# A causal mask seeded into PSUM by ScalarE instead of a mask matmul, and a later place for the projection weight's signs

**Trace summary.** How to read it: one execution, slowest core, us unless ns; L and a number is a source line. 1 busy time by engine, 2 the same in 40 slices (tenths; PEclk the granted TensorE clock), 3 DMA queues, 4 the chain that set the end, 5 groups by cost and what they waited for, 6 DMA issues and landing times.

```text
span 150.8 us, 3362 instructions
## 1 busy us (share of the span) xinstructions
PE 141.2 (94%) x1311; PEld 110.6 (73%) x1317; DVE 106.8 (71%) x228; ACT 82.4 (55%) x177; POOL 60.3 (40%) x85
## 2 busy tenths in 40 slices
PE   7999998999999998899887999998999899999992
PEld 6659998998868877777876877885475766644481
DVE  0189825736678999799999999957988999420131
ACT  3202333348895978968797775744598744410000
POOL 7800000059500345333332707993567994330000
DMA  5799999539400000000000000000000000011112
GB/s 181 225 418 417 410 372 423 219 69 431 205 0 4 0 7 0 4 0 4 0 7 0 0 0 2 4 0 0 0 4 0 0 2 0 4 70 70 70 70 70
DMA packets 3903, 14.18 MB, mean 94 GB/s; under 512 B 560, under 2 KB 816, under 8 KB 3504
## 3 DMA queue, kind: packets, MB, share of 16 engines
q1 hardware_dynamic: 3888, 13.98, 24.2%
HBM read 12.67 MB, written 1.31 MB: 93 GB/s over the span
## 4 chain that ended last, share of the span: by engine, by line
PE 67%; DVE 21%; ACT 7%; issue 2%; POOL 1%; DVEq 0%; POOLq 0%
PE bank L944 45%; PE o_ps L944 17%; DVE e L756 4%; DVE mx L753 4%; DVE ssum L761 3%; ACT qt L513 2%; PE bank L1072 2%; PE bank L1088 1%; DVE kt L734 1%; DVE squ L903 1%; DVE ms L769 1%; DVE v L737 1%; DVE sinv L762 1%; PE o_ps L964 1%; DVE ztl L802 1%
## 5 line engine op out<-in xcount | busy, mean ns | idle before, releaser
L447 POOL TENSOR_TENSOR gl<-squ,gh 128x384 f16<-128x384 f32 (+1 forms) x20 | 18.8, 956 | 11.7 <-ACT gh L581 11.7
L944 PE MATMUL bank<-zth,qfc 128*128 128x256 f16 (+2 forms) x84 | 22.2, 293 | 1.1 <-DVE ztl L802 1.0
L944 PE MATMUL bank<-ztl,qfc 128*128 128x256 f16 (+2 forms) x84 | 22.3, 293 | 0.0
L944 PE MATMUL o_ps<-qproj,gh 128*128 128x512 f16 (+1 forms) x60 | 19.6, 344 | 0.0
L944 PE MATMUL o_ps<-qproj,gl 128*128 128x512 f16 (+1 forms) x60 | 19.5, 344 | 0.0
L944 PE MATMUL bank<-wc,wqkv_s 128*128 128x129 f32 x160 | 19.3, 274 | 0.0
L944 PEld LDWEIGHTS bank<-wc,wqkv_s 128*128 128x128 f32 x160 | 18.7, 191 | 0.6 <-issue 0.5
L392 POOL TENSOR_TENSOR e<-e,ratio 128x240 f32<-128x240 f32 (+1 forms) x11 | 6.3, 576 | 29.6 <-DVE ratio L763 29.6
L640 ACT ACTIVATE rel<-bank 128x384 f32<-128x384 f32 (+1 forms) x20 | 8.7, 435 | 10.5 <-PE bank L944 10.5
L492 ACT ACTIVATE mt<-bank 128x258 f32<-128x258 f32 x10 | 3.9, 388 | 18.3 <-PE bank L944 18.3
L944 PE MATMUL bank<-kt,qt 64*60 64x60 f32 (+1 forms) x352 | 11.7, 217 | 1.5 <-issue 0.8
(11 more groups left out here) (150 smaller groups left out, 342.3 us busy)
## 6 DMA issues: line engine op xcount, KB each, us to landing
wqkv_s<-wqkv SPq DMA_DIRECT2D x10, 512.0 KB, 10.5
fc_raw<-w_fc SPq DMA_DIRECT2D x4, 640.0 KB, 8.4
proj_raw<-w_proj SPq DMA_DIRECT2D x2, 1280.0 KB, 7.6
wo_s<-wo SPq DMA_DIRECT2D x1, 1024.0 KB, 16.5
out<-orow SPq DMA_DIRECT2D x4, 256.0 KB, 2.0
pt_wcol<-xw SPq DMA_DIRECT2D x1, 576.0 KB, 3.7
wpos<-w_pos SPq DMA_DIRECT2D x1, 258.0 KB, 2.7
b_b<-b SPq DMA_DIRECT2D x1, 256.0 KB, 6.5
```

The costliest lines, as they stand in the source:

```text
L447: pool.tensor_tensor(gl[:, c, t0 * P:t1 * P], squ[k % 3][:, 0:(t1 - t0) * P], gh[:, c, t0 * P:t1 * P], ALU.subtract).then_inc(gl_rdy, 1)
L944: return pe.matmul(o, l, r, start=start, stop=stop, skip_group_check=True)
```

**Starting point.**

| what | before |
|---|---|
| median of 3 runs | 152.15 us (151.87 to 152.55) |
| the profiled execution: its own time, its span | 152.61 us, 150.8 us |
| PE, DVE, ACT, POOL busy | 141.2, 106.8, 82.4, 60.3 us |
| mean granted clock of TensorE | 1.0 of full speed |
| chain that ended last | PE 67%, DVE 21%, ACT 7% |
| exponentials of the 11 groups | first at 46.77 us, last at 76.75 us |
| DVE row maxima waiting for PE, 46 to 84 us | 1.9 us in 3 waits |
| ACT exponentials waiting for DVE, 46 to 84 us | 5.5 us in 6 waits |
| ACT Sign of a 128x1280 chunk | 1.27 us |

**Reference program.**

```python
h = patches @ W.T + b
# attention on layernorm(h)
scores = einsum('bhqd,bhkd->bhqk', q, k) / sqrt(dh)         # 16 maps per sequence
causal = triu(full((s, s), -inf), 1)
attn = softmax(scores + causal[None, None], axis=-1)
attn = attn[:, :nh] - attn[:, nh:] * lmbda
o = rms_normalised(einsum('bhqk,bhkd->bhqd', attn, v)) * (1 - L_INIT)
h = h + o @ wo.T
# feed-forward on layernorm(h)
def ternarize_weight(w):
    abs_mean = maximum(mean(abs(w)), 1e-05)
    return abs_mean * (sign(w) where abs(w) > 0.7 * abs_mean, else 0)
h = h + square(relu(layernorm(h) @ ternarize_weight(w_fc).T)) @ ternarize_weight(w_proj).T
```

**Change tried.** From group 2 on, ScalarE copies the mask into the score bank (a "seed") as soon as VectorE has read the bank's previous scores, ahead of that group's exponential, and signals it with a semaphore of its own; TensorE waits for the seed, skips the mask matmul and accumulates the scores onto what is in the bank. Groups 0 and 1 keep the mask matmul. The projection weight's Sign and Abs go by pairs of chunks (1024 columns instead of 512): two pairs in groups 3 to 6, two behind the attention, the fifth around the last transposition of the first feed-forward half.

```diff
@@ -75,6 +75,7 @@
 FC_POOL = (1, 2)
 FC_DVE = {1: 3, 3: 4}
 PROJ_DVE = {k + 7: k for k in range(HC)}
+PROJ_ACT = {3: 0, 4: 0, 5: 1, 6: 1}
 QK_ORDER = [c for j in range(NPAIR) for c in (j, NPAIR + j)]
 
 
@@ -243,6 +244,7 @@
         ring_mm, pads_rdy = sem("ring_mm"), sem("pads_rdy")
         q_ev = sem("q_ev")
         kv_ev = sem("kv_ev")
+        seed_rdy = sem("seed_rdy")
         s_mm, d_rdy, e_rdy, rat_rdy, a_rdy = sem("s_mm"), sem("d_rdy"), sem("e_rdy"), sem("rat_rdy"), sem("a_rdy")
         at_mm, at_rdy, av_mm, on_rdy = sem("at_mm"), sem("at_rdy"), sem("av_mm"), sem("on_rdy")
         ms_rdy, msq_rdy, root_rdy, rms_rdy, on2_rdy = (sem("ms_rdy"), sem("msq_rdy"), sem("root_rdy"), sem("rms_rdy"),
@@ -478,14 +480,16 @@
                 act.wait_ge(sign_rdy, k + 1)
                 act.activation(fc_raw[:, k, :], fc_raw[:, k, :], ACT.Abs, accum_out=part[:, 0, k:k + 1]).then_inc(abs_rdy, 1)
 
-            def sign_proj(c):
-                act.wait_ge(ld_proj[c // 5], 16)
-                act.activation(qproj[:, c, :], proj_raw[:, c, :], ACT.Sign).then_inc(sgnp_rdy, 1)
-
-            def abs_proj(c):
-                act.wait_ge(sgnp_rdy, c + 1)
-                act.activation(proj_raw[:, c, :], proj_raw[:, c, :], ACT.Abs,
-                               accum_out=part[:, 1, c:c + 1]).then_inc(abs_rdy, 1)
+            def sign_proj(p):
+                if p in (0, 2):
+                    act.wait_ge(ld_proj[p // 2], 16)
+                act.activation(qproj[:, 2 * p:2 * p + 2, :], proj_raw[:, 2 * p:2 * p + 2, :],
+                               ACT.Sign).then_inc(sgnp_rdy, 1)
+
+            def abs_proj(p):
+                act.wait_ge(sgnp_rdy, p + 1)
+                act.activation(proj_raw[:, 2 * p:2 * p + 2, :], proj_raw[:, 2 * p:2 * p + 2, :], ACT.Abs,
+                               accum_out=part[:, 1, p:p + 1]).then_inc(abs_rdy, 1)
 
             for f in range(NPC):
                 act.wait_ge(fold_mm, f + 1)
@@ -529,6 +533,10 @@
 
             def exps(g):
                 act.wait_ge(d_rdy, g + 1)
+                if g + 2 < NG:
+                    n = live(g + 2)
+                    act.activation(s_acc[g % 2].rearrange("p (c k) -> p c k", k=GP)[:, :, 0:n], mask[:, :, 0:n],
+                                   ACT.Copy).then_inc(seed_rdy, 1)
                 eg = e[g % 3][:, :, 0:live(g)]
                 act.activation(eg, eg, ACT.Exp, scale=rq8[:, g:g + 1]).then_inc(e_rdy, 1)
 
@@ -597,31 +605,26 @@
                     abs_fc(3)
                 if g == 3:
                     act.wait_ge(*evacuated(n_first - 1))
-                if 3 <= g < 9:
-                    sign_proj(g - 3)
-                    abs_proj(g - 3)
+                if g in PROJ_ACT:
+                    sign_proj(PROJ_ACT[g]) if g % 2 else abs_proj(PROJ_ACT[g])
             rms_root(0)
             output(3)
-            sign_proj(6)
             scale_keys(4)
             o_transposed(0)
             o_transposed(1)
             rms_root(1)
             output(4)
-            abs_proj(6)
-            sign_proj(7)
+            sign_proj(2)
             scale_keys(5)
             o_transposed(2)
-            abs_proj(7)
+            abs_proj(2)
             output(5)
-            sign_proj(8)
+            sign_proj(3)
             rms_root(2)
             o_transposed(3)
-            abs_proj(8)
-            sign_proj(9)
+            abs_proj(3)
             o_transposed(4)
             z_root(0)
-            abs_proj(9)
             z_row(0)
             z_row(1)
             o_transposed(5)
@@ -629,7 +632,9 @@
             z_hi(0)
             z_hi(1)
             z_row(2)
+            sign_proj(4)
             z_hi(2)
+            abs_proj(4)
             for k in range(2 * HC):
                 half, c = divmod(k, HC)
                 n_tok = (FFN_TILES[half][1] - FFN_TILES[half][0]) * P
@@ -919,8 +924,8 @@
                     z_vars(2)
                 if k == 2:
                     z_factors(2)
-                    dve.wait_ge(abs_rdy, KD + HC)
-                    dve.tensor_reduce(psm[:, 1:2], part[:, 1, :], AX.X, ALU.add).then_inc(ab_rdy, 1)
+                    dve.wait_ge(abs_rdy, KD + HC // 2)
+                    dve.tensor_reduce(psm[:, 1:2], part[:, 1, 0:HC // 2], AX.X, ALU.add).then_inc(ab_rdy, 1)
                 if k == 6:
                     threshold(1, abs_acc[1])
                 if k in (6, 8):
@@ -1028,8 +1033,9 @@
                     pe.wait_ge(q_ev, nq)
                     pe.wait_ge(kv_ev, u + 1 - nq)
                 if g >= 2:
-                    pe.wait_ge(d_rdy, g - 1)
-                mm(s_acc[g % 2], ident_b[:, :], mask[:, :, :].rearrange("p c k -> p (c k)"), True, False)
+                    pe.wait_ge(seed_rdy, g - 1)
+                else:
+                    mm(s_acc[g % 2], ident_b[:, :], mask[:, :, :].rearrange("p c k -> p (c k)"), True, False)
                 n = live(g)
                 t = slice(g * GTOK, g * GTOK + n)
                 for c in range(NPAIR):
```

**Predicted.** VectorE was taken to set the pace from 46 to 77 us. Copies 3.0 us, less idle time 1.2, lighter projection work 0.6, small gaps 0.15 and a mask matmul 0.3, gave plus 0.75 us: 152.9 us, range 151.9 to 154.1 us.

**After the run.** Slower: a run takes 0.92% more time than it did.

The kernel takes 153.38 us (median of 6 runs, 152.78 to 153.93) against 152.11 us before (6 runs, 151.87 to 152.55): 1.27 us more, ratio 1.0092 with a 95% interval of 1.0067 to 1.0117 (the quotient of the two medians, 1.0083, lies within it).

The account below looks back on a forecast made before the run.

Parts of the forecast that it names:

- VectorE sets the pace from 46 to 77 us: Between 46 and 77 us VectorE works nearly back to back; the critical chain passes through ScalarE at one place.
- A mask copy takes 0.5 us of ScalarE: Copies of 480 columns ahead of the exponentials: 0.5 us each, six before the last query evacuation, 3.0 us.
- The lighter Sign and Abs work in groups 3 and 4: ScalarE in the fourth and fifth groups: about 1.0 us of projection work against 1.3 us, giving back some 0.6 us.
- ScalarE's idle time ahead of two exponentials: ScalarE's idle 0.79 and 0.42 us before two exponentials was to absorb 1.2 us of the added copies.
- Smaller gaps: Small gaps ahead of the last query evacuation were to give back 0.15 us.
- The mask matmul that is gone ahead of group 6's scores: TensorE ahead of the seventh group's scores: minus 0.3 us; the other removed matmuls do not count.
- Behind group 6 nothing makes up for the delay: Afterwards VectorE has no slack up to the last softmax groups, so the delay stays; moved signs cost nothing.
- The sum, 0.75 us: Whole kernel: evacuation about 1.05 us later, scores 0.75 us later, so plus 0.75 us; slower had chance 0.45.
- The way to not slower: With copies of 0.35 us the backlog vanishes in idle time and the dropped mask matmul shows: 151.9 us.

**Why the kernel is slower, and where the prediction was off.**

The main cause: the mask copies for groups 2 to 7 take 3.01 us of ScalarE ahead of its last query evacuation (its copy of projected queries out of their bank), for which group 6's scores wait; these scores came 1.11 us later, and that delay stays to the end. Counted from group 0's subtraction, group 6's row maximum began after 18.42 us instead of 17.31 us, and what follows took 87.35 us instead of 87.41 us. With the copies for groups 8 to 10 alone, behind that evacuation, the row maximum began after 17.18 us and the kernel took 151.69 us, against 151.84 us for the kernel before on that chip; with the copies for groups 2 to 7 alone it began after 18.41 us and the kernel took 153.04 us. The 1.11 us of the traces are 0.7% of the time and lie within the interval of the measured ratio, 1.0092 (1.0067 to 1.0117).

Along the chain that ended last, the 1.11 us come in three steps. The copies for groups 2 and 3 make earlier query evacuations late, TensorE and then VectorE wait, and the chain enters ScalarE 0.69 us later, with group 4's subtraction. From there to the last query evacuation ScalarE takes 4.54 us instead of 3.81 us, 0.73 us more: the copies for groups 6 and 7 hold it up by 1.00 us, and the lighter Sign and Abs work gives 0.25 us back. The mask matmul that is gone takes off 0.31 us. By this trace, the copies for groups 4 and 5 end in idle time and stand in no part of the chain; no run leaves out these two alone.

Point by point:

- *VectorE sets the pace from 46 to 77 us, and the chain crosses over to ScalarE at one place, up to the last query evacuation.* Right for the kernel before and for that crossing: after the change the chain runs through ScalarE without a gap from 57.4 to 62.5 us and leaves it by that evacuation. It is no longer the only one: the changed kernel's chain is also on ScalarE from 45.9 to 50.2 us, through the copies for groups 2 and 3. The Trainium skill, "PSUM — Partial Sum Buffer", section "Engine vs sequencer instructions", says that ScalarE's queue is a strict first-in, first-out one. The trace agrees: the last query evacuation, at 61.97 us, stands behind every copy and exponential ahead of it in the program, the last of them at 60.89 and 61.38 us.
- *A mask copy takes 0.5 us of ScalarE, six of them 3.0 us.* Right. A row of one lasts 0.56 to 0.58 us, and the exponentials behind the six begin 0.52, 0.49, 0.49, 0.51, 0.51 and 0.49 us after the copies: 3.01 us. By the Trainium skill, "ScalarE: Activation LUTs", section "What ACT_TABLE_LOAD costs", an activation with immediate scale and bias takes 186 ns and 0.833 ns for each column, and neighbours overlap by about 93 ns; for 480 columns that is 0.59 us, or 0.49 us from start to start, an estimate with which the rows agree.
- *The lighter Sign and Abs work in groups 3 and 4 gives back 0.6 us.* Right in the changed kernel, where ScalarE was behind: the spans from their start to their end fell from 1.37 to 1.05 us and from 1.29 to 1.04 us, together 0.57 us. With this part of the change alone, the work saved in group 3 became idle time (0.42 us before, 0.75 us with it), and group 6's maximum came only 0.12 us earlier.
- *ScalarE's idle time ahead of two exponentials, 0.79 and 0.42 us, takes up 1.2 us.* Wrong, and this is the term that failed: it took up 0.61 + 0.17 = 0.78 us. To take up all of it, the subtractions that end this idle time would have had to stay in their old places. But the same backlog makes the query evacuations late; these hold the banks for which TensorE's next projections wait (2.6 us in 5 waits after, 1.0 us in 2 before, from 46 to 84 us); and VectorE then waits 0.17 and 0.33 us for the keys. So the subtractions of groups 3 and 4 came 0.68 us later, and ScalarE still waited for them, 0.18 and 0.25 us. Smaller gaps took 0.24 us, not 0.15 us. The last evacuation was late by 3.01 - 0.57 - 0.78 - 0.24 = 1.42 us, where the prediction had 1.05 us.
- *The mask matmul that is gone ahead of group 6's scores saves 0.3 us, and the others nothing, since TensorE binds nowhere else from 46 to 77 us.* Right for the one: 1.42 us of delay at the evacuation became 1.11 us at the scores, 0.31 us less. Right also that the others save nothing, as far as the runs go: the traces show no row maximum of groups 2 to 5 or 7 to 10 waiting for scores, before or after, and with the copies for groups 8 to 10, which replace three mask matmuls, what follows group 6's maximum took 87.33 us, against 87.34 us without. But TensorE did come to bind elsewhere: VectorE waited for its late keys.
- *Behind group 6 nothing makes up for the delay, and the Sign and Abs work moved there costs nothing.* Right. From group 6's maximum to the end, the kernel before, the changed one, and those with parts of the change took 87.33 to 87.41 us.
- *The sum, 0.75 us.* Too small by 0.36 us against the 1.11 us of the traces, and by 0.52 us against the 1.27 us between the medians, of which the traces leave 0.16 us open. Of the 0.36 us, the idle time counted too high accounts for plus 0.42 us and the smaller terms together for minus 0.06 us. The direction and the range held.
- *The way to not slower, copies of 0.35 us.* It did not come: the copies took what was estimated.

The regrouped Sign and Abs work is not part of the cause: with it alone the kernel took 152.02 us, a ratio of 1.0004 (0.9987 to 1.0022). With the mask copies alone the kernel took 153.61 us, a ratio of 1.0099 (1.0066 to 1.0132).

**What to carry to other kernels.**

Moving work from a busy engine to a less busy one is judged by what stands behind it in the receiver's queue: copies of half a microsecond were free behind the last query evacuation, and of 3.01 us of them ahead of it 1.11 us reached the end. Count idle time as a cushion only after asking who ends it. Here the engine that ended it depended, by two steps, on the engine that was to be cushioned, and a third of the cushion was gone. A change that is free in one stretch of a loop and dear in another can be applied to the free stretch alone, but free is not yet a gain: the copies for groups 8 to 10 saved nothing that the traces show.

**What the runs showed that I had not expected.**

Ahead of the change, the six kernels have the same instructions, yet group 0's subtraction began anywhere between 45.23 and 46.08 us of the span, 0.85 us apart, which is more than half of the loss looked for. Part of it can be read from the traces: in the kernel before, VectorE took up a small load, that of `lamt`, at 22.61 us, against 21.69 to 21.90 us in the other five, and TensorE then waited 0.44 us, up to 23.47 us, a wait that no other trace shows. Why the load came late, and what sets the rest of the spread, stays open. Spans of single profiles, 150.8 and 151.0 us here, could not show the loss; the stretch from a common event to the end did, to within 0.1 us, and two pairs of kernels that are alike up to group 6's maximum agreed there to 0.01 us (17.18 and 17.19 us, 18.41 and 18.42 us).
